# Attention scores and a GRU recurrence: score banks handed over one by one, first group's attention stored after the score loads, opening gates moved among the scores

### What is the reference?

```python
def reference(targets, history_states, W_w, W_b, xu_w, ..., ln2_b):   # inputs are B x T x 128
    aw = jnp.einsum('bti,hi->bth', targets, W_w) + W_b
    att = jax.nn.softmax(jnp.sum(aw * history_states, -1, keepdims=True), axis=1)
    xu, xr, xg = (history_states @ w.T + b for w, b in ((xu_w, xu_b), (xr_w, xr_b), (xg_w, xg_b)))
    def step(h, xs):
        xu_t, xr_t, xg_t, a_t = xs
        u = jax.nn.sigmoid(xu_t + h @ hu_w.T + hu_b) * a_t
        r = jax.nn.sigmoid(xr_t + h @ hr_w.T + hr_b)
        g = jnp.tanh(xg_t + r * (h @ hg_w.T + hg_b))
        return (1.0 - u) * h + u * g, None
    h, _ = jax.lax.scan(step, zeros, xs)          # over the 200 time steps
    return jnp.concatenate([h, targets[:, 0]], axis=-1) @ ln2_w.T + ln2_b
```

### What was edited?

- The dots' PSUM ring is four single banks instead of two pairs, with `xg_ps[1]` in place of `u_ps[1]`; `a_v` and `a_dots` count halves of a unit.
- Dots are kept in two half buffers, and each is copied to the scores one unit after it is full; the first group's softmax runs among the second group's first units.
- The first group's attention is stored and loaded after the last score loads. Of the second group's, the first 128 rows are stored, one row is loaded alone and then the rest; the last 72 rows are stored after that. `targ0` is loaded after them.
- The opening slots of both groups take their history from a small input of its own, `x_open`, loaded at the start; their gates are computed among the last 20 units, with two more loads of ScalarE tables around the second softmax. The order of the opening's operations changes on each engine.

The diff, cut to its core:

```diff
+    V_BANKS = 4
...
-        v_ps = [[h_ps[0], h_ps[1]], [hg_ps, u_ps[1]]]
+        v_ps = [h_ps[0], h_ps[1], hg_ps, xg_ps[1]]
...
-        s_dots = sb("s_dots", [P, KB, BODY])
+        s_dots = [sb(f"s_dots{i}", [P, KB, HALF]) for i in range(2)]
...
-            sp.dma_start(targ0_T[:, :, :], targ0).then_inc(targ0_in, DMA)
-
-            def store_att(g):
+            sp.dma_start(x_open[:, :, :], x_open_hbm).then_inc(x_open_in, DMA)
...
-                sp.wait_ge(att_out, (g + 1) * 2 * DMA)
-                for c in range(2):
-                    load_att(g, c, c * TC)
...
             with nc.Fori(1, A_ITERS, engines=(ENGINE.SP,), hint_back_edge=True) as i:
                 for b in range(BUFS):
-                    sp.wait_ge(a_v, i * BODY - (BODY - (b + 1) * TC))
+                    sp.wait_ge(a_v, i * (2 * BODY) - 2 * (BODY - (b + 1) * TC))
                     load_hist_at(b, 0, i * BUFS + b)
...
-            store_att(0)
...
+            store_att_lo(0)
+            store_att_hi(0)
+            sp.wait_ge(att_out, 2 * DMA)
+            for c in range(2):
+                load_att(0, c, c * TC)
             for b in range(BUFS):
-                sp.wait_ge(a_v, UNITS - BODY + (b + 1) * TC)
+                sp.wait_ge(a_v, 2 * (UNITS - BODY + (b + 1) * TC))
                 load_hist(b, b // 2, b % 2)
-            store_att(1)
+            store_att_lo(1)
+            sp.wait_ge(att_out, 3 * DMA)
+            sp.dma_start(att_bc[1][0][:, 0:1, :], att_dram[1, 0:1, :].partition_broadcast(P))\
+                .then_inc(att_first_in, DMA)
+            sp.dma_start(att_bc[1][0][:, 1:TC, :], att_dram[1, 1:TC, :].partition_broadcast(P))\
+                .then_inc(att_in[1][0], DMA)
+            load_att(1, 1, TC)
+            store_att_hi(1)
+            sp.wait_ge(att_out, 4 * DMA)
+            sp.dma_start(targ0_T[:, :, :], targ0).then_inc(targ0_in, DMA)
...
-            for j in range(2):
-                split_low(j, j)
-            with nc.Fori(0, B_ITERS - 1, engines=(ENGINE.Pool,), hint_back_edge=True) as i:
+            for j in range(G):
+                split_low(j, j, x_open[:, j, :])
+            weigh(0, 0, 0)
+            for j in range(2, 4):
+                split_low(j, j, x_of(j))
+            pool.wait_ge(att_first_in, DMA)
+            pool.wait_ge(u_done, 2)
+            nc.gpsimd.tensor_tensor(ua_sb[1][:, :], u_sb[1][:, :], att_bc[1][0][:, 0, :], ALU.mult).then_inc(ua_done, 1)
+            for j in range(2, SLOTS):
+                if j == 3:
+                    pool.wait_ge(att_in[1][0], DMA)
+                slot(0, j, True)
...
@@ -259,15 +287,16 @@
 
             def unit_a(first, i, j):
                 b = j // TC
-                n = i * BODY + (first + j)
                 if j % TC == 0:
                     pe.wait_ge(hist_in[b], (i + (first // BODY + 1)) * DMA)
-                pe.wait_ge(a_dots, n + 1)
-                for k in range(KB):
-                    last = nc.tensor.matmul(v_ps[j % 2][k // 2][:, k % 2 * VC:k % 2 * VC + P + 1],
-                                            hist_buf[b][:, j % TC, k * P:(k + 1) * P], w_att[:, :],
-                                            start=True, stop=True)
-                last.then_inc(a_v, 1)
+                for h in range(2):
+                    q = 2 * (j % 2) + h
+                    pe.wait_ge(a_dots, i * (2 * BODY) + (2 * (first + j) + h + 1))
+                    for k in range(2):
+                        last = nc.tensor.matmul(v_ps[q][:, k * VC:k * VC + P + 1],
+                                                hist_buf[b][:, j % TC, (2 * h + k) * P:(2 * h + k + 1) * P],
+                                                w_att[:, :], start=True, stop=True, skip_group_check=True)
+                    last.then_inc(a_v, 1)
...
-            with nc.Fori(0, A_ITERS, engines=(ENGINE.PE,), hint_back_edge=True) as i:
-                for j in range(BODY):
-                    unit_a(0, i, j)
-            pe.wait_ge(w_hi_ready, 1)
-            for g in range(G):
-                nc.tensor.matmul(xg_ps[g][:, :], hi(XU), w_hi[:, 0:N], start=True, stop=True, skip_group_check=True)
-            for j in range(BODY):
-                unit_a(T, 0, j)
-            att_transpose(0)
-            with nc.Fori(1, A_ITERS, engines=(ENGINE.PE,), hint_back_edge=True) as i:
-                for j in range(BODY):
-                    unit_a(T, i, j)
-
...
-            def gates_of_history(n, s, opening):
+            def opening_gates(n):
+                pe.wait_ge(xl_done, n + 1)
+                from_history(u_ps[n], XU, n, True, True).then_inc(u_mm, 1)
+                if n > 0:
+                    pe.wait_ge(r_done, n)
+                from_history(r_ps, XR, n, True, True).then_inc(r_mm, 1)
+
+            def opening_candidate(n):
+                pe.wait_ge(rg_done, n + 1)
+                from_history(xg_ps[n], XG, n, False, True).then_inc(xg_mm, 1)
+
+            def mark_written(g):
+                nc.tensor.matmul(xg_ps[g][:, :], hi(XU), w_hi[:, 0:N], start=True, stop=True, skip_group_check=True)\
+                    .then_inc(xg_set, 1)
...
+            with nc.Fori(0, A_ITERS, engines=(ENGINE.PE,), hint_back_edge=True) as i:
+                for j in range(BODY):
+                    unit_a(0, i, j)
+            for j in range(BODY):
+                unit_a(T, 0, j)
+            att_transpose(0)
+            with nc.Fori(1, A_ITERS - 1, engines=(ENGINE.PE,), hint_back_edge=True) as i:
+                for j in range(BODY):
+                    unit_a(T, i, j)
+            pe.wait_ge(w_hi_ready, 1)
             pe.wait_ge(w_lo_ready, 1)
+            mark_written(0)
             pe.wait_ge(attT_lo_out, 1)
             pe.wait_ge(attT_hi_out, 1)
-            gates_of_history(0, 0, True)
-            pe.wait_ge(a_dots, UNITS + 2)
-            gates_of_history(1, 1, True)
-            pe.wait_ge(rg_done, 1)
-            from_history(xg_ps[0], XG, 0, False, True).then_inc(xg_mm, 1)
+            for j in range(BODY):
+                unit_a(T, A_ITERS - 1, j)
+                if j in (TC, 2 * TC):
+                    opening_gates(j // TC - 1)
+            pe.wait_ge(a_dots, 2 * UNITS + V_BANKS)
+            mark_written(1)
+            for n in range(G):
+                opening_candidate(n)
             att_transpose(1)
-            gates_of_history(2, 2, False)
-            pe.wait_ge(rg_done, 2)
-            from_history(xg_ps[1], XG, 1, False, True).then_inc(xg_mm, 1)
+            gates_of_history(2, 2)
             pe.wait_ge(attT_lo_out, 2)
             pe.wait_ge(attT_hi_out, 2)
             for j in range(2, SLOTS):
...
+            softmax_exp(0)
+            evict_att(0)
+            nc.scalar.preload_act_table(ACT.Sigmoid)
+            act.wait_ge(x_open_in, DMA)
+            for n in range(G):
+                nc.scalar.activation(x_hi[n][:, :], x_open[:, n, :], ACT.Copy).then_inc(xh_done, 1)
             act.wait_ge(bias_ready, 1)
-            reset_gate(0, 0)
-            split_high(0, 2, 2, True)
-            update_gate(0, 0)
+            for n in range(G):
+                reset_gate(n, n)
+                update_gate(n, n)
+            nc.scalar.preload_act_table(ACT.Exp)
+            softmax_exp(1)
+            nc.scalar.preload_act_table(ACT.Sigmoid)
             candidate(0, 0)
             evict_att(1)
-            reset_gate(1, 1)
-            split_high(0, 3, 3, True)
-            update_gate(1, 1)
             round_state(0, 0)
+            for s in range(2, 4):
+                split_high(0, s, s, True)
             for j in range(2, SLOTS):
...
                     dve.wait_ge(targ_in[b], (i + (first // BODY + 1)) * DMA)
-                dve.wait_ge(a_v, i * BODY + (first + j + 1))
-                for k in range(KB):
-                    v = v_ps[j % 2][k // 2][:, k % 2 * VC:k % 2 * VC + P + 1]
-                    last = nc.vector.tensor_tensor_reduce(
-                        out=prod_junk[:, j % 2, k, :], in0=v[:, 0:P], in1=targ_buf[b][:, k, j % TC, :],
-                        scale=1.0, scalar=v[:, P:P + 1], op0=ALU.mult, op1=ALU.add,
-                        accum_out=s_dots[:, k, j:j + 1])
-                last.then_inc(a_dots, 1)
-                if j == BODY - 1:
-                    dve.wait_ge(a_dots, i * BODY + (first + BODY + 2))
-                    nc.vector.tensor_copy(scores[:, :, bass.ds(i * BODY + first, BODY)], s_dots[:, :, :])\
-                        .then_inc(a_sum, 1)
+                for h in range(2):
+                    v = v_ps[2 * (j % 2) + h]
+                    dve.wait_ge(a_v, i * (2 * BODY) + (2 * (first + j) + h + 1))
+                    for m in range(2):
+                        k = 2 * h + m
+                        last = nc.vector.tensor_tensor_reduce(
+                            out=prod_junk[:, j % 2, k, :], in0=v[:, m * VC:m * VC + P],
+                            in1=targ_buf[b][:, k, j % TC, :], scale=1.0, scalar=v[:, m * VC + P:m * VC + P + 1],
```

(135 more changed lines are left out.)

### What does the profiler show before the change?

How to read it: one execution, slowest core, us unless ns; L and a number is a source line. 1 busy time by engine, 2 the same in 40 slices (tenths; PEclk the granted TensorE clock), 3 DMA queues, 4 the chain that set the end, 5 groups by cost and what they waited for, 6 DMA issues and landing times.

```text
span 2247.3 us, 34210 instructions
## 1 busy us (share of the span) xinstructions
PE 2147.3 (96%) x10408; PEld 1745.5 (78%) x10408; DVE 1809.0 (80%) x5236; ACT 1227.2 (55%) x2020; POOL 1019.6 (45%) x806
## 2 busy tenths in 40 slices
PE   7989868897899999999999999999999999999999
PEld 6777757776778888888888888888888888888886
DVE  7999869997678777777787787777877878778777
ACT  0000000002677777777777777777777777777776
POOL 0000000001555666656656666566565665666654
PEclk9999989999999999999999999999999999999999
DMA  9999969997323324323324333334334334234220
GB/s 403 424 425 424 398 274 424 424 425 295 134 95 142 138 97 142 135 99 144 130 103 145 126 108 144 121 113 144 117 117 145 112 117 149 107 117 154 103 94 11
DMA packets 47281, 422.22 MB, mean 188 GB/s; under 512 B 5256, under 2 KB 5384, under 8 KB 6296
## 3 DMA queue, kind: packets, MB, share of 16 engines
q1 hardware_dynamic: 47256, 421.91, 47.9%
HBM read 420.55 MB, written 1.34 MB: 188 GB/s over the span
## 4 chain that ended last, share of the span: by engine, by line
PE 83%; DVE 10%; issue 3%; DMA 3%; ACT 0%; DVEq 0%; POOL 0%; SPq 0%; POOLq 0%; ACTq 0%
DVE prod_junk L473 8%; PE h_ps L267 8%; PE r_ps L309 4%; PE xg_ps L299 4%; PE r_ps L299 4%; PE u_ps L306 4%; PE hg_ps L306 4%; PE u_ps L309 4%; PE r_ps L301 4%; PE xg_ps L301 4%; PE hg_ps L305 4%; PE u_ps L305 4%; PE u_ps L300 4%; PE r_ps L305 4%; PE hg_ps L309 4%; PE u_ps L299 4%
## 5 line engine op out<-in xcount | busy, mean ns | idle before, releaser
L230 POOL TENSOR_TENSOR x_lo<-hist_buf,x_hi 128x512 fp32r<-128x512 f32 x400 | 518.6, 1297 | 1207.7 <-ACT x_hi L401 1207.7
L239 POOL TENSOR_TENSOR ua<-u,att_bc 128x512 f32<-128x512 f32 x400 | 519.3, 1298 | 12.7 <-DMA att_bc<-att_dram 6.8
L412 ACT ACTIVATE xg_ps<-xg_ps,w_nat 128x512 f32<-128x512 f32 x400 | 264.8, 662 | 368.9 <-PE xg_ps L301 368.9
L529 DVE SCALAR_TENSOR_TENSOR keep<-ua,h_ps 128x512 f32<-128x512 f32 x398 | 273.7, 688 | 225.7 <-POOL ua L239 225.7
L549 DVE TENSOR_TENSOR h_lo<-h_ps,h_hi 128x512 fp32r<-128x512 f32 x398 | 275.3, 692 | 103.8 <-ACT h_hi L426 100.0
L421 ACT ACTIVATE u<-u_ps,gate_bias 128x512 f32<-128x512 f32 x400 | 276.7, 692 | 78.0 <-PE u_ps L309 78.0
L267 PE MATMUL h_ps<-w_att,hist_buf 128*128 128x129 f32 x1600 | 236.4, 292 | 76.6 <-DVE s_dots L473 51.4
L544 DVE SCALAR_TENSOR_TENSOR xg_ps<-hg_ps,w_nat,r 128x512 f32<-128x512 f32 x398 | 298.6, 750 | 1.3 <-PE hg_ps L309 1.3
L416 ACT ACTIVATE r<-r_ps,gate_bias 128x512 f32<-128x512 f32 x400 | 276.3, 691 | 21.9 <-PE r_ps L301 4.0
L538 DVE TENSOR_TENSOR h_ps<-xg_ps,keep 128x512 f32<-128x512 f32 x396 | 277.0, 700 | 13.5
L473 DVE CUSTOM_DVE_ANT_0 prod_junk<-h_ps,targ_buf 128x128 f32<-128x128 f32 x800 | 237.2, 353 | 62.5 <-DMA targ_buf<-in_targ 28.3
(11 more groups left out here) (79 smaller groups left out, 4145.3 us busy)
## 6 DMA issues: line engine op xcount, KB each, us to landing
hist_buf<-in_hist SPq DMA_DIRECT2D x160, 1280.0 KB, 10.8
targ_buf<-in_targ SPq DMA_DIRECT2D x80, 1280.0 KB, 16.5
att_bc<-att_dram SPq DMA_DIRECT2D x80, 1280.0 KB, 7.5
w_nat<-in_w_all SPq DMA_DIRECT2D x1, 515.5 KB, 24.7
targ_T<-in_targ SPq DMA_DIRECT2D x1, 512.0 KB, 25.5
att_dram<-attT_lo SPq DMA_DIRECT2D x2, 256.0 KB
out_dram<-out_sb SPq DMA_DIRECT2D x2, 256.0 KB, 2.0
att_dram<-attT_hi SPq DMA_DIRECT2D x2, 144.0 KB
```

The lines of the kernel that those rows point to most:

```text
L230: nc.gpsimd.tensor_tensor(x_lo[s % XB][:, :], x_of(s), x_hi[s % XB][:, :].bitcast(F32), ALU.subtract)\
L239: nc.gpsimd.tensor_tensor(ua_sb[g][:, :], u_sb[g][:, :], att_bc[g][c][:, t % TC, :], ALU.mult)\
```

### How fast was the old version?

| | before |
|---|---|
| median time, three runs | 2248.07 us |
| profiled execution: time / span | 2249.24 us / 2247.3 us |
| PE busy | 2147.3 us (96%) |
| DVE busy | 1809.0 us (80%) |
| ScalarE busy | 1227.2 us (55%) |
| GpSimd busy | 1019.6 us (45%) |
| mean TensorE clock granted in the profile | 0.991 |
| DVE product and dot of one block (L473), mean of one | 353 ns |
| one chunk of history or of targets | 1280 KB |
| chain that ended last, by engine | PE 83%, DVE 10%, DMA 3%, issue 3% |

### Did it help?

Faster: a run takes 1.4% less time than it did.

The kernel after takes 2216.61 us (median of four runs, 2216.57 to 2216.76) beside 2248.36 us before (now of four runs): 31.7 us less, ratio 0.9859 with a 95% interval of 0.9847 to 0.9871. The forecast was 2208 us with a range of 2202 to 2224 us.

What follows compares the result with a forecast made beforehand. The prediction took the kernel as bound by its loads until the last dot. Scores ending 37 us sooner led to 41 us saved at the multiply, less 1 us for opening matmuls and low clock: 2208 us, range 2202 to 2224.

Steps and rivals of the forecast that it cites:

- Until the last dot the kernel is bound by its loads: Score phase: DMA engines fully busy at 424 GB/s from 120 to 200 us; five units need 2.62 MB, 6.18 us.
- The score loads run on: about 29 us sooner: Between the groups: loads no longer stop from about 277.5 to 300.7 us or wait behind the attention's first loads (6.2 us).
- The hand-over by banks can't shorten the loads, only end the scores closer behind their data: Dots: DVE may go from 1.22 to about 1.10 us a unit, with the 6.18 us of loads for five units unchanged.
- The last targets land near 500 us: End of score loads: 80 x 2.62 + 1.1 MB over 424 GB/s plus 3 us slower start; scores end near 506 us.
- The queue keeps some 6 us: Behind the scores: the second group's store queues behind 7.9 MB (18.5 us, about 502 to 521 us), keeping some 6 us.
- the 41 us forecast at the multiply: Start of the second group's recurrence: its first multiply begins near 525 us instead of 566.1, so 41 us are saved.
- One row, about 2 us: After the second group's store, itself about 2 us: loading one attention row ahead of the multiply takes about 2 us.
- The recurrence isn't touched: Recurrence behind the second group's first multiply: no change claimed.
- 1 us in hand: Allowance of 1 us taken off the gain for the opening's matmuls inside the last units and longer low clock.
- The route to the other side: After the softmax: engines fall short of loads, queued attention costs more than the hole; about 2255 us, chance of slower 0.03.

### Why was the prediction right in its direction and range, and 8.6 us too low?

- **The main cause.** The scores end 32.7 us sooner (510.6 us instead of 543.3), and that takes two things together. The score loads no longer stop between the groups: the DMA engines stayed full from 275 us on, where they had been nearly idle from about 278 to 300 us. And PE and DVE got fast enough to keep up with loads that run on; single banks are enough for that. With the first group's store moved behind the loads and nothing else the scores ended 16.4 us sooner (2232.8 us); with single banks and nothing else 7.3 us sooner (2249.1 us, no gain); with both, and the rest as before, 32.6 us sooner. The later copies and the softmax among the units do most of it too: the kernel as changed, but with the banks in pairs, ended its scores at 515.3 us. Behind the scores the other edits and the queue nearly cancel: the gap from the scores' end to the multiply that opens the second group's recurrence went from 22.8 to 24.5 us, so this multiply began at 535.1 us instead of 566.1. The effects don't add up: with both edits alone the kernel took 2230.9 us, since an opening that waits for queued history and a longer recurrence cost 13.2 us of its span, and with the store put back between the groups, all else as in the change, it took 2225.6 us, since a hole in the loads is paid for but the queue is then empty.
- **"Until the last dot the kernel is bound by its loads."** This premise was wrong. The DMA engines were full, but a body of 20 units took 25.2 us, its loads take 24.7 us at 424 GB/s, and DVE waited for no targets from 120 to 260 us: the hand-over between PE and DVE and the copy at the end of a body set the pace. With single banks alone a body took 24.7 us and DVE did wait for targets.
- **"The score loads run on: about 29 us sooner."** Right for the kernel as changed: from 275 to 285 us the loads ran at 421 to 426 GB/s. The prediction gave all of it to the moved transfers, though, and with them alone the scores ended 16.4 us sooner. That the pace it needs was part of the same change is luck as far as this term goes.
- **"The hand-over by banks can't shorten the loads, only end the scores closer behind their data."** Wrong as a reason: it does not shorten the loads, but it lets the engines keep up with them. Beside the moved store, single banks took the end of the scores from 526.9 to 510.7 us. In the kernel as changed little of this shows: with pairs again the scores ended 4.7 us later, and even that was swallowed by the queue, as the multiply began at 535.2 us; the 4.5 us that this kernel took more (2221.1 us) lie in the recurrence. It still had the copies one unit late, and four bodies took 97.8 us, 24.5 us each, just under the loads' 24.7.
- **"The last targets land near 500 us."** This term was too small by 4.9 us: they landed at 504.8 us. It took the mean rate over all bytes. From 500 to 504 us the trace shows the DMA engines at a share of 0.46 and then 0.09: the bytes were mostly in, and the transfer was not complete. The targets of one body earlier had landed at 480.15 us, 24.6 us before, so the rhythm of 24.7 us a body held to the end and what the sum left out is how far each landing lags behind its bytes. The dots behind it were right, 5.6 us against 5.5.
- **"The queue keeps some 6 us."** This is the term that was sized worst; the 41 us forecast at the multiply are already net of it, and 31.0 were measured. The 7.9 MB in front of the second group's store were put at 502 to 521 us; they were issued from 505.9 us on, and the store behind them completed at 529.9 us, 12.8 us after its issue. With an empty queue, in the kernel with the store put back, it took 2.0 us. With two of the history loads issued behind the attention the wait was 5.1 us and the kernel took 2207.4 us. So the store waited 10.8 us longer than with an empty queue, and two loads taken out of its way gave 9.2 us of kernel time back. By the Trainium skill, DMA: Bandwidth & Descriptors, section Queues, rings and completion order, descriptors are consumed in ring order on each DMA engine, and a semaphore's increment lands only after every earlier write of that engine. This case's three waits of 12.8, 5.1 and 2.0 us agree with it.
- **"One row, about 2 us."** It took 5.1 us, and 4.9 us both with two history loads split off and with the store put back, where the queue ahead of it was empty. In each of them at least three more transfers were issued within 1.6 us of it; whether these slowed it was not tried. Loading one row ahead bought far less than its size suggests: the whole chunk had taken 6.6 us from issue to its first use in the kernel before.
- **"The recurrence isn't touched."** Right within 1.6 us for this change (1681.2 and 1679.6 us). It isn't a rule: with single banks alone it was 6.1 us longer, and no part of it had been edited.
- **The sum.** The multiply began at 535.1 us and not near 525. The loads behind the scores were issued 3.9 us late (505.9 for 502 us), their 7.9 MB took some 3 us longer than at 424 GB/s, and the row took 3 us more: that accounts for the 10 us. At the end 1.6 us of it came back in the recurrence, and the forecast had 1 us in hand. The later end of the scores (510.6 for 506 us) is not a term of its own, since the store could have been issued 4.6 us later without loss. For the same reason a store issued sooner gained less than its lead. With the opening, copies and softmax of the kernel before behind the moved store and single banks, the store was issued 14.6 us later than in the kernel after, since ScalarE first waits for history that the queue holds back, but the multiply began only 6.0 us later, at 541.1 us.
- **The route to the other side** named in the prediction, engines that fall short of the loads after the softmax, is what the kernel with the store moved alone took; it cost half of the gain and not the sign.

### What carries over to other kernels?

- Before a transfer is moved behind a stream of loads, compare the paces to a few per cent: a stage whose loads take 24.7 us and whose engines take 25.2 us can win little from fuller loads, however full the DMA engines look, and a speed-up of the engines that is worth nothing by itself can be what the move needs.
- What is issued last on a queue is paid for by what is needed first behind it. After a change of order, list what stands before the next critical transfer in bytes, and put what isn't needed for long (here two history chunks, ten slots early) behind it: that was 9 us for four lines.
- For the landing of the last transfer, use the measured spacing of landings and the time from issue to landing, not total bytes over the mean rate.

### What did the runs show of the hardware that was not expected?

- **A transfer completes after its bytes' share of the rate has dropped.** At the end of the score loads the DMA share fell to 0.46 at 500 us and to 0.09 at 502 us, and the last targets landed at 504.8 us. The landing one body earlier came 24.6 us before, in step with 24.7 us of loads a body, so this lag is not of the end alone. What it consists of was not tried.
- **A store completed only behind what was queued before it**: 12.8, 5.1 and 2.0 us for the same 256 KB, with 7.9 MB, 5.2 MB and nothing waiting ahead of it.
- **DVE can stop in straight-line code with its data ready, and longest when the loads are full.** It stopped for 4.8 us in the two kernels with single banks and the old opening, and one of them, with single banks alone, lost in its recurrence what it had gained (6.2 us). The DMA share was 0.98 to 0.99 in both stops. Shorter stops stand in the kernel before (1.3 us at 625.6 us), with the store moved alone (1.6 us at 609.5 us) and with the banks in pairs (2.2 us at 588.3 us), all at a DMA share of 0.01. In each of the five the profile has an instruction transfer in the stop or less than 0.5 us ahead of it. By the Trainium skill, Runtime: NRT & Kernel Launch, section Instruction fetch mechanics, engines fetch their program in blocks by DMA of their own and the cost of a block's edge is mostly hidden. The stops would fit a fetch that is not hidden and that full loads hold up, but no run changed only that, both long ones come from runs on one chip, and the cause stays open.
- **TensorE's granted clock fell to the lower level after PE had stood idle**: 0.50 of full speed, which is 1.2 of 2.4 GHz, from 514 to 524 us in the kernel after, once PE had stood mostly idle from 509 to 512.7 us. Its matmuls of 512 columns there took 0.63 us instead of 0.40.
